# A graph-attention-LSTM kernel on one core: who loads u, and in which pieces the gated rows are asked for

## The chip, the cores and the metric

The kernel runs on one core of a Trainium2 chip. The metric is the device time of one execution in microseconds (us). The core has TensorE (PE, matmuls), VectorE (DVE), ScalarE (ACT), GpSimd (POOL) and SyncE (SP). Here SP issues nearly all plain DMAs, and GpSimd issues the indirect ones. The transfers of both run on the core's 16 DMA engines.

## The reference

N = 1250 nodes with D = 1024 features, E = 40000 edges of R = 8 relations:

```
xn = layernorm(x)
u  = sum over r of mean_r(xn[src]) @ weight[r]  + xn @ root + bias
z  = concat(u, xn) @ w_gate + b_gate
x1 = x + tanh(u)*z + xn*(1 - z) + attention(xn) @ Wo     # linear attention: elu+1 of q and k, gate sigmoid(xn Wg + bg)
x2 = x1 + lstm_step(layernorm(x1))                       # gates i, c, o from a zero state (N as one step's batch)
```

`attention` gives 1250 x 1024 rows "o", gated and normalised, which go through Wo; u goes through the upper half of w_gate.

## The kernel before

All products are in fp32, made of three passes each: a matrix is split into a high part (`aThi`, `Whi`, fp32r) and the rest (`aTlo`, `Wlo`). The nodes are cut into T = 10 tiles of 128 (the last has 98). The work of TensorE is a fixed list of **units**: a unit (kind, half h of the output columns, tile i) is 24 matmuls of 512 columns into one of three PSUM banks. The kinds run in the order Y (relations), R (root), V, K, X, G, **Q** (12 units each half, with the attention read-out beside them), **O** (o @ Wo), **C** (u @ w_gate), then the LSTM's I, T, F. `place(O_, 0, 6)` is the number of unit 6 of O, first half; below it is called O0.6. The semaphore `prod` counts finished units. Within a unit, `k` counts the eight steps of three matmuls; every engine's program walks over the same list of units and has its share of the work at a fixed unit and step. Nothing is scheduled at run time: each engine works its own list in order and waits on semaphores.

What stands around the change:

- In Q1 (second half of Q) GpSimd multiplies the attention output into `og`, which holds the gate rows (L1923; counted by `gated`). A group is tiles 0 to 2, 3 to 5, or 6 to 9. When a group's eight head pairs are done, SP stores it to DRAM, `store_o(g)` (L681, L684), and `load_o(g)` reads it back in another layout: four DMAs of 128 KB a tile, "quarters" (`load_quarters`, L576; the last tile has eight smaller ones, L578 and L579). VectorE then turns a tile in 32 x 32 blocks into `aTraw` (`turn_o`, L1225), ScalarE casts it into `aThi` (L1059), VectorE makes `aTlo` (L1219), and only then may TensorE begin unit O0.t (it waits for `o_lo`). The turns stand at Q1.9 to Q1.11 (tiles 0 to 2), O0.0 to O0.2 (3 to 5) and O0.4 to O0.7 (6 to 9), each at step 3.
- Before, all quarters of all tiles raise one semaphore, `o_in`, and `turn_o` of any tile waits until its whole group has landed. `load_o(g)` also waits until the groups in front are turned.
- u lies in DRAM (`u_d`). `load_u(t)`, on SP, reads tile t in the same quarters into `uio`. `tanh_u` (ScalarE, L1086) reads it at the units that `th_at` names: every second unit from O0.5 on. `make_th` (VectorE, L1245) then subtracts xn, which SP has loaded into `tx`, and SP stores the result (`store_th`, L713). `turn_u(t)` (VectorE) stands at O1.(t+1), for unit C0.t.
- VectorE evicts each O unit with xs (a residual that `load_xs` brings into `bias_sb`, L699), one unit later. TensorE waits with unit q until unit q-3 is evicted. SP stores the evicted tile (L617) and loads weights (L565).
- In C, GpSimd makes two products per tile (`cring`, L1928, L1929), which VectorE's eviction of a C unit waits for (L1619).

Of the kernel before, what the change touches and what calls it, by code (L numbers as in the profile page):

```python
# [14 lines left out]
N = 1250  # L15
# [3 lines left out]
T = 10  # L19
# [35 lines left out]
U_AFTER = [3, 3, 3, 4, 6, 7, 8, 9, 10, 10]  # L55
# [74 lines left out]
def place(kind, h, i, r=0):  # L130

    return POS[stage_of(kind, h, r), i]
# [47 lines left out]
TURN_O_AT |= {place(O_, 0, t - 3): t for t in range(3, 6)}  # L180
TURN_O_AT |= {place(O_, 0, t - 2): t for t in range(6, T)}
STORE_O_AT = {place(Q_, 1, 6): 0, place(Q_, 1, 10): 1, place(O_, 0, 2): 2}


LOAD_U_AT = {place(O_, 0, 2 + 2 * i): i for i in range(4)}
LOAD_U_AT |= {place(O_, 0, 9): 4}
LOAD_U_AT |= {place(O_, 1, i): 5 + i for i in range(5)}

# [24 lines left out]
def build(nc, x, src, dst, edge_type, weight, root, bias, w_gate, b_gate, Wq, Wk, Wv, Wg, bg, Wo,  # L215
          W_iT, b_i, W_oT, b_o, W_cT, b_c, out):
    with ExitStack() as ctx:
        def sem(name):
            return ctx.enter_context(nc.semaphore(name))
# [168 lines left out]
        z_in = [sem(f"z_in{i}") for i in range(2)]  # L388
        rows_st = sem("rows_st")
        x1n_st = [sem(f"x1n_st{i}") for i in range(2)]  # L390
        o_in = sem("o_in")
        edges_in, edges_made, tail_made, codes_st, samples_in = (
            sem(n) for n in ("edges_in", "edges_made", "tail_made", "codes_st", "samples_in"))
        place_const, run_made, runs_in = sem("place_const"), sem("run_made"), sem("runs_in")
# [137 lines left out]


        def th_at(q):
            t, odd = divmod(q - place(O_, 0, 5), 2)
            return t if 0 <= t < T and not odd else None


# [21 lines left out]
        def _(sp):  # L560
# [122 lines left out]
                if g == 2:  # L683
                    sp.dma_start(o_d[rows(T - 1), :], og[0:width(T - 1), T - 1, :]).then_inc(rows_st, 16)  # L684

            def load_o(g):
                sp.wait_ge(rows_st, 16 * (4 if g == 2 else g + 1))
                if g:
                    sp.wait_ge(o_turned, 3 * g)
                for t in group_tiles(g):  # L690
                    load_quarters(og[:, t, :], o_d, t, o_in)

            def load_xs(h, t):
                n = T * h + t
# [11 lines left out]
            def store_th(t):  # L706
                sp.wait_ge(th_made, t + 1)
                done = th_st[t % TH_SEMS]
                for a in range(4):
# [4 lines left out]
                    else:  # L714
# [1 line left out]
                        rest = N - t * 128 - 96  # L716
                        sp.dma_start(th_d[N - rest:N, cols],
                                     tx[32 * a + 32 - rest:32 * a + 32, t % 2, 3 * QUARTER:4 * QUARTER]).then_inc(done, 16)

            def load_u(t):  # L720
                sp.wait_ge(o_turned, U_AFTER[t])
                if t >= U_SEMS:
                    sp.wait_ge(u_in[t % U_SEMS], quarters_in(t - U_SEMS, U_SEMS))
                load_quarters(uio[t], u_d, t, u_in[t % U_SEMS])

            def load_c(n):
                h, t = divmod(n, T)
# [100 lines left out]
            for q in range(UNITS + 1):  # L828
# [4 lines left out]
                if q < UNITS:  # L833
# [34 lines left out]
                        load_xs(h, i)  # L868
                    if q in STORE_O_AT:
                        store_o(STORE_O_AT[q])  # L870
                    if q - 1 in STORE_O_AT:
                        load_o(STORE_O_AT[q - 1])
                    if q == place(O_, 0, 3):
                        load_tx(0)
                    if q == place(O_, 0, 5):
                        load_tx(1)
                    if q in LOAD_U_AT:
                        load_u(LOAD_U_AT[q])
                    if th_at(q - 2) is not None:
                        store_th(th_at(q - 2))  # L880
                    if q > place(O_, 0, 7) and th_at(q + 1) is not None:
                        load_tx(th_at(q + 1))
                    for h2 in range(2):
                        for t in range(T):
# [314 lines left out]
        def _(dve):  # L1199
# [29 lines left out]

            def turn_o(t):  # L1230
                g = min(t // 3, 2)
                dve.wait_ge(o_in, 16 * sum(quarter_transfers(p) for p in range(group_tiles(g).stop)))
                dve.wait_ge(prod, place(Q_, 1, 4 * g + 3) + 1)
                turn_quarters(og[:, t, :], t, o_turned)

# [531 lines left out]
        def _(pool):  # L1767
# [52 lines left out]
            def send_sums(h, t):  # L1820
# [2 lines left out]
                    u_d if h else ua_d, bass.IndirectOffsetOnAxis(ap=whose[:, h, t, 0:1], axis=0),  # L1823
                    U[t % 2][:, :], None, bounds_check=N - 1, oob_is_err=False).then_inc((u_st if h else ua_st)[t % 2], 16)

            def general_sums():

                pool.wait_ge(meta_done, 1)
                general = pool.value_load(meta[0:1, 0:1], min_val=0, max_val=1)
                with pool.If(general > 0):  # L1830
                    pool.wait_ge(xc_st, 16)
                    with pool.Fori(0, T * EC) as i:
                        pool.wait_ge(x_tab, i * 9 + 9)
                        pool.sem_inc(x_pass_pool, 1)
                        pool.indirect_dma_start(
                            x_inv[0:EP, 0:1], None, inv_d, bass.IndirectOffsetOnAxis(ap=x_idx[0:EP, 1:2], axis=0),
                            bounds_check=128 * B - 1, oob_is_err=False).then_inc(x_scale, 16)
                        for h in range(2):
                            if h:
                                pool.wait_ge(x_rows[0], i * 16 + 16)  # L1840
                                pool.sem_inc(x_pass_pool, 1)
                            pool.indirect_dma_start(
                                x_raw[0:EP, :].bitcast(F32), None, y_d[h],
                                bass.IndirectOffsetOnAxis(ap=x_idx[0:EP, 2 * h:2 * h + 1], axis=0),
                                bounds_check=HALF_R * N - 1, oob_is_err=False).then_inc(x_rows[h], 16)
# [70 lines left out]
            for a in range(24):  # L1916
# [4 lines left out]
                for w, t, n in ((128, 3 * g, slice(0, 3)), (width(T - 1), T - 1, slice(3, 4)))[0:2 if g == 2 else 1]:  # L1921
                    o = og[0:w, t:t + n.stop - n.start, pair * 128:(pair + 1) * 128]
                    nc.gpsimd.tensor_tensor(o, o, part[0:w, a % 2, n, :], ALU.mult).then_inc(gated, 1)  # L1923
            for n in range(2 * T):
                t = n % T
                c = cring[0:width(t), n % 3, :, :]
# [31 lines left out]
```

## Time and profile before

| what | us |
|---|---|
| median of 3 runs | 2185.07 |
| lowest and highest | 2183.94, 2188.18 |
| the profiled execution's own time | 2183.96 |
| its span in the profile | 2182.2 |
| TensorE busy | 2159.3 (99%) |
| VectorE busy | 1220.8 (56%) |
| GpSimd busy | 692.3 (32%) |
| ScalarE busy | 441.1 (20%) |

The span is the time from the first to the last instruction that the profiler saw; the profiled execution itself took 1.8 us more. Views of the profile name a group of instructions by line, engine, operation and tile. "Idle before" is the time in which an engine had nothing to do before an instruction, and what released it. Starts are in us from the span's start.

### The profile page before, as it was taken

How to read it: one execution, taken by the hardware profiler on the slowest of the kernel's cores; microseconds unless marked ns; L12 is line 12 of the kernel's file. 1: busy time of each engine (PE TensorE's matmuls, PEld its weight loads, DVE VectorE, ACT ScalarE, POOL GpSimd, SP SyncE). 2: the span in 40 equal slices, each digit the busy share in tenths (PEclk: the TensorE clock that was granted, in tenths of full speed). 3: DMA queues.
4: the chain of work that ended last, by engine and by line, in shares of the span. 5: the costliest groups of instructions: out<-in, count | busy, mean ns of one | idle time of the engine just before them, and what ended most of it. 6: DMA issues, size and time to landing. Idle time of an engine off the chain costs nothing.

```text
span 2182.2 us, 25185 instructions
## 1 busy us (share of the span) xinstructions
PE 2159.3 (99%) x9802; PEld 1745.9 (80%) x9802; DVE 1220.8 (56%) x1648; ACT 441.1 (20%) x618; POOL 692.3 (32%) x587
## 2 busy tenths in 40 slices
PE   8999999999999999999999999999998999999999
PEld 6877788888888887888778778879986888788787
DVE  6331678726666566675766577663355658534233
ACT  3221111211111111100221211112222213321121
POOL 4103002055555555544645345531210054000000
PEclk9999999999999999999999999999999999999999
DMA  7543321457788988783978788864259988603102
GB/s 254 190 132 95 108 86 49 135 175 227 249 291 280 313 304 298 241 298 113 322 243 301 264 281 301 286 199 146 80 174 269 276 278 268 177 21 128 56 33 80
DMA packets 220114, 437.59 MB, mean 201 GB/s; under 512 B 37319, under 2 KB 73620, under 8 KB 219994
## 3 DMA queue, kind: packets, MB, share of 16 engines
q1 hardware_dynamic: 156794, 250.09, 35.4%
q0 software_dynamic: 63200, 185.89, 25.4%
q8 instruction: 77, 1.26, 0.2%
q14 instruction: 43, 0.35, 0.0%
HBM read 363.07 MB, written 113.90 MB: 219 GB/s over the span
## 4 chain that ended last, share of the span: by engine, by line
PE 97%; DMA 1%; DVE 1%; SPq 1%; issue 0%; ACT 0%; DVEq 0%; ACTq 0%
PE acc L1032 90%; PE acc L1027 5%; PE agg L965 1%; PE misc L950 1%; DMA og<-o_d 0%; DMA o_d<-og 0%; SPq L576 0%; PE tp L914 0%; DVE Wlo L1209 0%; DVE aTraw L1225 0%; DMA xr<-in_x 0%; PE agg L1040 0%; PE acc L1040 0%; DVE stats L1257 0%; PE tp L922 0%
## 5 line engine op out<-in xcount | busy, mean ns | idle before, releaser
L1032 PE MATMUL acc<-Whi,aThi 128*128 128x512 f32 (+1 forms) x2872 | 1137.2, 396 | 10.1 <-DVE aTlo L1219 8.8
L1032 PE MATMUL acc<-Whi,aTlo 128*128 128x512 f32 (+1 forms) x2872 | 1132.7, 394 | 0.1
L1032 PE MATMUL acc<-Wlo,aThi 128*128 128x512 f32 (+1 forms) x2872 | 1129.4, 393 | 0.0
L1032 PEld LDWEIGHTS acc<-Whi,aThi 128*128 128x128 f32 (+1 forms) x2872 | 533.3, 186 | 142.6 <-issue 9.4
L1032 PEld LDWEIGHTS acc<-Whi,aTlo 128*128 128x128 f32 (+1 forms) x2872 | 533.2, 186 | 133.7
L1032 PEld LDWEIGHTS acc<-Wlo,aThi 128*128 128x128 f32 (+1 forms) x2872 | 534.3, 186 | 132.0
L1816 POOL DMA_INDIRECT ring<-y_d,edge x390 | 480.9, 1233 | 430.7 <-DVE U L1441 157.7
L1209 DVE TENSOR_TENSOR Wlo<-Wraw,Whi 128x1024 fp32r<-128x1024 f32 x152 | 185.7, 1225 | 317.8 <-ACT Whi L1051 287.4
L1067 ACT COPY res<-acc 128x512 f32<-128x512 f32 (+1 forms) x180 | 105.7, 587 | 833.9 <-PE acc L1032 747.0
L1441 DVE SCALAR_TENSOR_TENSOR U<-ring,edge,U 128x1024 f32<-128x1024 f32 x180 | 230.5, 1281 | 21.3 <-DMA ring<-y_d,edge 20.9
L1441 DVE SCALAR_TENSOR_TENSOR odd<-ring,edge,odd 128x1024 f32<-128x1024 f32 x170 | 217.6, 1280 | 27.2 <-DMA ring<-y_d,edge 27.0
L1051 ACT CAST Whi<-Wraw 128x1024 fp32r<-128x1024 f32 x152 | 158.9, 1047 | 172.2 <-DMA Wraw<-in_L_mix_Wg 48.9
L1571 DVE TENSOR_TENSOR res<-acc,bias_sb 128x512 f32<-128x512 f32 x99 | 68.5, 692 | 212.5 <-PE acc L1032 125.2
L1114 ACT ACTIVATE res<-res 128x512 f32<-128x512 f32 (+1 forms) x59 | 37.4, 633 | 281.6 <-DVE res L1571 281.6
L1803 POOL DMA_INDIRECT slot_d<-table,slot x20 | 21.8, 1088 | 228.1 <-DVEq L1401 222.6
L1550 DVE SCALAR_TENSOR_TENSOR res<-acc,res 128x512 f32<-128x512 f32 (+3 forms) x44 | 28.1, 638 | 100.4 <-ACT res L1080 100.4
L1928 POOL TENSOR_TENSOR cring<-cring 128x512 f32<-128x512 f32 (+1 forms) x20 | 28.3, 1417 | 165.1 <-DMA cring<-base_d 165.1
L1027 PE MATMUL acc<-aThi,Whi 128*128 128x384 f32 (+1 forms) x192 | 69.5, 362 | 0.0
L1923 POOL TENSOR_TENSOR og<-og,part 128x384 f32<-128x384 f32 (+1 forms) x32 | 27.7, 875 | 128.5 <-DVE part L1601 128.5
L1027 PE MATMUL acc<-aThi,Wlo 128*128 128x384 f32 (+1 forms) x192 | 67.6, 352 | 0.0
L1027 PE MATMUL acc<-aTlo,Whi 128*128 128x384 f32 (+1 forms) x192 | 67.6, 352 | 0.0
L1078 ACT ACTIVATE res<-acc 128x512 f32<-128x512 f32 (+3 forms) x44 | 24.4, 555 | 175.9 <-PE acc L1032 93.1
(180 smaller groups left out, 1021.4 us busy)
## 6 DMA issues: line engine op xcount, KB each, us to landing
y_d<-res SPq DMA_DIRECT2D x144, 256.0 KB
Wraw<-in_L_gnn_weight SPq DMA_DIRECT2D x64, 512.0 KB
Wraw<-in_L_gnn_w_gate SPq DMA_DIRECT2D x16, 512.0 KB
ring<-y_d,edge POOLq DMA_INDIRECT x390
xr<-in_x SPq DMA_DIRECT2D x9, 512.0 KB, 4.4
xn_d<-xnb SPq DMA_DIRECT2D x9, 512.0 KB, 5.3
xs_d<-xr SPq DMA_DIRECT2D x9, 512.0 KB, 5.4
ur_d<-res SPq DMA_DIRECT2D x18, 256.0 KB
```

The source lines that it names most:

```text
L1027: mm = nc.tensor.matmul(to, a[:, s % 2, k, cols], b[:, k, c0:c0 + w], start=start, stop=stop)
L1032: mm = nc.tensor.matmul(to, a[:, k, rows(i)], b[:, s % 2, k, :], start=start, stop=stop)
L1051: nc.scalar.copy(granule(Whi, n), granule(Wraw, n)).then_inc(w_hi, 1)
L1067: nc.scalar.copy(res[0:width(i), q % 3, :], acc[0:width(i), q % 3, :]).then_inc(evac_a, 1)
L1114: nc.scalar.activation(a, a, ACT.Tanh if kind == T_ else ACT.Sigmoid).then_inc(gate_act, 1)
L1209: nc.vector.tensor_tensor(granule(Wlo, n), granule(Wraw, n), granule(Whi, n).bitcast(F32), ALU.subtract).then_inc(w_lo, 1)
L1441: nc.vector.scalar_tensor_tensor(to, g, scale, to, ALU.mult, ALU.add).then_inc(u_acc, 1)
L1550: nc.vector.scalar_tensor_tensor(a, p, 0.0, a, ALU.max, ALU.add).then_inc(evac_v, 1)
L1571: nc.vector.tensor_tensor(to, p, bias_sb[0:w, n % 2, :], ALU.add).then_inc(evac_v, 1)
L1816: pool.indirect_dma_start(ring[:, j % RING, :], None, a, bass.IndirectOffsetOnAxis(ap=index, axis=0), bounds_check=top - 1, oob_is_err=Fal ...
L1923: nc.gpsimd.tensor_tensor(o, o, part[0:w, a % 2, n, :], ALU.mult).then_inc(gated, 1)
L1928: chain(nc.gpsimd.tensor_tensor(c[:, 1, :], c[:, 1, :], c[:, 0, :], ALU.mult))
```

## The change

- `load_u` moves from SP's program to GpSimd's, behind the gated products and ahead of the `cring` products. It waits there for `prod` to reach `LOAD_U_AT[t]`: tiles 0 to 3 at the starts of O0.3, O0.5, O0.7 and O0.9, tiles 4 to 9 at those of O1.2 to O1.7. On SP these stood at O0.2, O0.4, O0.6, O0.8, O0.9 and O1.0 to O1.4.
- `load_o` takes a tile in place of a group. There are two semaphores, `o_in[0]` and `o_in[1]`, for even and odd tiles. Tile t is asked for once tile t-2 has landed; the wait for the turns in front is gone. `turn_o(t)` waits for its own tile (and for those of its parity in front). Tiles 0 to 5 are asked for at the same units as before; of the last group, tiles 6 and 7 at O0.3, 8 at O0.4, 9 at O0.5.
- `th_at` begins at O0.6 in place of O0.5, and with it the loads of `tx` and the stores of th are a unit later.

```diff
 STORE_O_AT = {place(Q_, 1, 6): 0, place(Q_, 1, 10): 1, place(O_, 0, 2): 2}
-LOAD_U_AT = {place(O_, 0, 2 + 2 * i): i for i in range(4)}
-LOAD_U_AT |= {place(O_, 0, 9): 4}
-LOAD_U_AT |= {place(O_, 1, i): 5 + i for i in range(5)}
+LOAD_O_AT = {place(Q_, 1, 7): (0, 1, 2), place(Q_, 1, 11): (3, 4, 5), place(O_, 0, 3): (6, 7), place(O_, 0, 4): (8,),
+             place(O_, 0, 5): (9,)}
+LOAD_U_AT = [place(O_, 0, 3 + 2 * t) for t in range(4)] + [place(O_, 1, t - 2) for t in range(4, T)]
...
-        o_in = sem("o_in")
+        o_in = [sem(f"o_in{i}") for i in range(2)]
...
-            t, odd = divmod(q - place(O_, 0, 5), 2)
+            t, odd = divmod(q - place(O_, 0, 6), 2)
...
-            def load_o(g):
-                sp.wait_ge(rows_st, 16 * (4 if g == 2 else g + 1))
-                if g:
-                    sp.wait_ge(o_turned, 3 * g)
-                for t in group_tiles(g):
-                    load_quarters(og[:, t, :], o_d, t, o_in)
+            def load_o(t):
+                g = min(t // 3, 2)
+                if t == 3 * g:
+                    sp.wait_ge(rows_st, 16 * (4 if g == 2 else g + 1))
+                if t >= 2:
+                    sp.wait_ge(o_in[t % 2], quarters_in(t - 2, 2))
+                load_quarters(og[:, t, :], o_d, t, o_in[t % 2])
...
-                    if q - 1 in STORE_O_AT:
-                        load_o(STORE_O_AT[q - 1])
-                    if q == place(O_, 0, 3):
+                    for t in LOAD_O_AT.get(q, ()):
+                        load_o(t)
+                    if q == place(O_, 0, 4):
                         load_tx(0)
-                    if q == place(O_, 0, 5):
+                    if q == place(O_, 0, 6):
                         load_tx(1)
-                    if q in LOAD_U_AT:
-                        load_u(LOAD_U_AT[q])
...
             def turn_o(t):
                 g = min(t // 3, 2)
-                dve.wait_ge(o_in, 16 * sum(quarter_transfers(p) for p in range(group_tiles(g).stop)))
+                dve.wait_ge(o_in[t % 2], quarters_in(t, 2))
...
+            def load_u(t):
+                pool.wait_ge(prod, LOAD_U_AT[t])
+                pool.wait_ge(o_turned, U_AFTER[t])
+                if t >= U_SEMS:
+                    pool.wait_ge(u_in[t % U_SEMS], quarters_in(t - U_SEMS, U_SEMS))
+                for a in range(4):
...
+                        pool.dma_start(part, blocks(u_d[rows(t), cols])).then_inc(done, 16)
```

SP's list from the store of the last group (L681, L684) to its last quarters, before the change (`uio` is u's tile, `og` with [waits rows_st] the first quarter of tile 6):

```order
L681 DMA o_d<-og 128x3x1024 [waits gated]
L684 DMA o_d<-og 98x1024
L576 DMA uio_127<-u_d 32x4x256 [waits o_turned]
L576 DMA uio_127<-u_d 32x4x256 x3
L617 DMA base_d<-res 128x512 [waits evac_v]
L565 DMA Wraw<-in_L_mix_Wo 128x2x512 [waits prod]
L699 DMA bias_sb<-xs_d 128x512 [waits evac_v]
L576 DMA og<-o_d 32x4x256 [waits o_turned,rows_st]
L576 DMA og<-o_d 32x4x256 x11
L578 DMA og<-o_d 32x3x256
L579 DMA og<-o_d 32x256
```

The same stretch of SP's list with the change, from the same store to the quarters of tile 7:

```order
L681 DMA o_d<-og 128x3x1024 [waits gated]
L684 DMA o_d<-og 98x1024
L617 DMA base_d<-res 128x512 [waits evac_v]
L565 DMA Wraw<-in_L_mix_Wo 128x2x512 [waits prod]
L700 DMA bias_sb<-xs_d 128x512 [waits evac_v]
L576 DMA og<-o_d 32x4x256 [waits o_in0,rows_st]
L576 DMA og<-o_d 32x4x256 x3
L576 DMA og<-o_d 32x4x256 [waits o_in1]
L576 DMA og<-o_d 32x4x256 x3
```

The four quarters of u have left the stretch between the store and the loads. Where one wait stood ahead of 20 quarters (12 of tiles 6 to 8, 8 of tile 9), there are now two tiles, each with a wait of its own; base store, weights and xs follow before tile 8.

GpSimd's list at the end of the gated products, before:

```order
L1923 TENSOR_TENSOR og<-og,part 128x3x128 [waits g_in5,num_out]
L1923 TENSOR_TENSOR og<-og,part 98x128
L1928 TENSOR_TENSOR cring<-cring 128x512 [waits c_in0]
L1929 TENSOR_TENSOR cring<-cring 128x512 [waits pool_step]
L1928 TENSOR_TENSOR cring<-cring 128x512 [waits c_in1]
```

and with the change (`uio_127` and `uio_128` are u's tiles 0 and 1):

```order
L1931 TENSOR_TENSOR og<-og,part 98x128
L1829 DMA uio_127<-u_d 32x4x256 [waits o_turned,prod]
L1829 DMA uio_127<-u_d 32x4x256 x3
L1829 DMA uio_128<-u_d 32x4x256 [waits o_turned,prod]
L1829 DMA uio_128<-u_d 32x4x256 x3
```

The other eight tiles follow in the same way: 44 DMAs, 4 of each tile and 8 of tile 9, now stand between GpSimd's gated products and its `cring` products.

## Rows read from the trace of the kernel before

**Rows 1.** The page: span, and busy time of each engine.

```profile
span 2182.2 us, 25185 instructions
PE 2159.3 (99%) x9802; PEld 1745.9 (80%) x9802; DVE 1220.8 (56%) x1648; ACT 441.1 (20%) x618; POOL 692.3 (32%) x587
```

**Rows 2.** Waits of TensorE: waited for, us in total, times, longest.

```profile
PE acc L1032 <- DVE aTlo L1219: 8.8, 1, 8.8
PE tp L922 <- DVE xnb L1272: 7.8, 1, 7.8
PE acc L1032 <- DVE aTlo L1666: 0.7, 1, 0.7
```

**Rows 3.** The chain that ended last: start, us, what.

```profile
1624.19 10.04 DMA o_d<-og
...
1643.31 6.14 DMA og<-o_d
1649.47 1.25 DVE aTraw L1225
...
1653.20 519.00 PE acc L1032 x2232
```

**Rows 4.** Timeline of TensorE, 1643 to 1662: start, us.

```profile
1644.05 0.39 PE L1032 MATMUL acc<-Whi,aTlo 128*128 128x512 f32 x1
1653.20 0.76 PE L1032 MATMUL acc<-Whi,aThi 128*128 128x512 f32 x1 [8.76 <-DVE aTlo L1219]
...
1657.18 0.51 PE L1032 MATMUL acc<-Whi,aThi 128*128 128x512 f32 x1
1657.52 0.39 PE L1032 MATMUL acc<-Wlo,aThi 128*128 128x512 f32 x1
```

**Rows 5.** Busy time by stretch; behind POOL: PEclk, DMA share, GB/s.

```profile
1644.40:1653.20 8.80, 0.04 (x1) 0.03 (x1) 3.58 (x3) 1.97 (x2) 0.00 (x0) 0.66 1.12 270
1653.20:1659.00 5.80, 5.80 (x17) 4.62 (x18) 3.84 (x4) 1.98 (x2) 0.00 (x0) 0.64 1.10 270
```

**Rows 6.** Timeline of SP's queue, 1535 to 1800: start, us.

```profile
1571.75 0.37 SPq L681 DMA_DIRECT2D o_d<-og  x1
1577.03 7.17 SPq L576 DMA_DIRECT2D og<-o_d  x12
...
1591.95 0.38 SPq L681 DMA_DIRECT2D o_d<-og  x1
...
1607.34 5.54 SPq L576 DMA_DIRECT2D og<-o_d  x12
...
1623.72 0.43 SPq L681 DMA_DIRECT2D o_d<-og  x1
...
1634.25 5.54 SPq L576 DMA_DIRECT2D og<-o_d  x12
```

**Rows 7.** Timeline of VectorE, 1590 to 1665.

```profile
1611.62 0.66 DVE L1550 SCALAR_TENSOR_TENSOR res<-acc,res 128x482 f32<-128x482 f32 x1 [0.81 <-ACT res L1080]
1616.89 1.25 DVE L1225 STREAM_TRANSPOSE aTraw<-og 128x1024 f32<-128x1024 f32 x1 [4.62 <-DMA og<-o_d]
...
1651.83 1.23 DVE L1219 TENSOR_TENSOR aTlo<-aTraw,aThi 128x1024 fp32r<-128x1024 f32 x1
```

**Rows 8.** DMA issues of 1610 to 1660: count, KB each, median us to landing.

```profile
og<-o_d SPq DMA_DIRECT2D x19, 128.0 KB, 5.7
...
uio<-u_d SPq DMA_DIRECT2D x12, 128.0 KB, 6.9
bias_sb<-xs_d SPq DMA_DIRECT2D x5, 256.0 KB, 5.6
```

**Rows 9.** Tile uio: time from issue to landing of all of u's quarters.

```profile
DMA to landing us min/median/max: 3.1/6.3/9.7
```

**Rows 10.** Tile bias_sb, 1600 to 1730: the same for the loads of xs.

```profile
DMA to landing us min/median/max: 4.9/5.6/10.5
```

**Rows 11.** GpSimd's gathers: ns min/median/max, first and last start.

```profile
L1816 POOL DMA_INDIRECT ring<-y_d,edge x390: 984/993/3555, 470.5 to 1448.4; - x195
```

**Rows 12.** Timeline of GpSimd, 1010 to 1050: start, us.

```profile
1028.43 0.99 POOL L1816 DMA_INDIRECT ring<-ur_d,whose  x1 [0.30 <-issue]
1029.72 0.99 POOL L1816 DMA_INDIRECT ring<-y_d,edge  x1 [0.30 <-issue]
1031.01 0.99 POOL L1816 DMA_INDIRECT ring<-y_d,edge  x1 [0.30 <-issue]
1032.31 1.90 POOL L1816 DMA_INDIRECT ring<-y_d,edge  x1 [0.30 <-issue]
```

**Rows 13.** Timeline of VectorE at the same place.

```profile
1032.12 1.23 DVE L1443 TENSOR_TENSOR U<-ring,U 128x1024 f32<-128x1024 f32 x1 [7.90 <-DMA ring<-ua_d,whose]
```

**Rows 14.** Waits of VectorE, 1560 to 1800.

```profile
DVE A L1619 <- POOL cring L1929: 21.6, 9, 4.4
```

**Rows 15.** Timeline of GpSimd, 1724 to 1760.

```profile
1739.24 1.29 POOL L1928 TENSOR_TENSOR cring<-cring 128x512 f32<-128x512 f32 x1 [116.04 <-DMA cring<-base_d]
1740.62 1.29 POOL L1929 TENSOR_TENSOR cring<-cring 128x512 f32<-128x512 f32 x1
```

More of the change, by code:

```diff
@@ L718, in store_th @@
                                      tx[32 * a + 32 - rest:32 * a + 32, t % 2, 3 * QUARTER:4 * QUARTER]).then_inc(done, 16)
[L720 to L724, printed above, removed]
             def load_c(n):
@@ L870, in _ @@
                         store_o(STORE_O_AT[q])
-                    if q - 1 in STORE_O_AT:
-                        load_o(STORE_O_AT[q - 1])
-                    if q == place(O_, 0, 3):
+                    for t in LOAD_O_AT.get(q, ()):
+                        load_o(t)
+                    if q == place(O_, 0, 4):
                         load_tx(0)
-                    if q == place(O_, 0, 5):
+                    if q == place(O_, 0, 6):
                         load_tx(1)
-                    if q in LOAD_U_AT:
-                        load_u(LOAD_U_AT[q])
                     if th_at(q - 2) is not None:
                         store_th(th_at(q - 2))
-                    if q > place(O_, 0, 7) and th_at(q + 1) is not None:
+                    if q > place(O_, 0, 8) and th_at(q + 1) is not None:
                         load_tx(th_at(q + 1))
@@ L1824, in send_sums @@
                     U[t % 2][:, :], None, bounds_check=N - 1, oob_is_err=False).then_inc((u_st if h else ua_st)[t % 2], 16)
+            def load_u(t):
[4 more added lines that the diff above has]
+                for a in range(4):
+                    part = uio[t][32 * a:32 * a + 32, :].rearrange("p (m f) -> p m f", f=QUARTER)
+                    cols, done = slice(a * QUARTER, (a + 1) * QUARTER), u_in[t % U_SEMS]
+                    if t < T - 1:
+                        pool.dma_start(part, blocks(u_d[rows(t), cols])).then_inc(done, 16)
+                    else:
+                        pool.dma_start(part[:, 0:3, :], blocks(u_d[t * 128:t * 128 + 96, cols])).then_inc(done, 16)
+                        pool.dma_start(part[:, 3, :], u_d[TAIL:N, cols]).then_inc(done, 16)
             def general_sums():
@@ L1923, in _ @@
                     nc.gpsimd.tensor_tensor(o, o, part[0:w, a % 2, n, :], ALU.mult).then_inc(gated, 1)
+            for t in range(T):
+                load_u(t)
             for n in range(2 * T):
```

## The prediction

> **What bounds the kernel now.** I read the page's busy times first: TensorE works 2159.3 of 2182.2 us [rows 1], so an edit can only win what TensorE waits, or lose by making it wait. Its waits are the next view [rows 2]. Two are long: 7.8 us at the start of the program, which the change doesn't touch, and 8.8 us for one `aTlo`, once. The timeline of TensorE puts that one at 1653.20, ahead of O0.6, the first unit that needs a tile of the last group [rows 4]. The chain that ended last tells what came before it [rows 3]: the store of the last group's gated rows (10.04 us), then the quarters issued one after another, the last of them at 1643.31 and landing after 6.14 us, then VectorE's turn at 1649.47, then `aTlo`, and from 1653.20 on nothing but TensorE. All 20 quarters have to land before tile 6 may be turned, though it needs four.
>
> The stall costs more than its 8.8 us. While TensorE was idle the granted clock fell: 0.66 in the stretch of the stall and 0.64 in the one behind it [rows 5]. Matmuls there start about 0.43 us apart, the 1.2 GHz level of the two (1.2 and 2.4), and from 1657.52 on at the higher level [rows 4]. A warm matmul takes 519.00 / 2232 = 0.232 us (that stretch holds the slow ones too, which changes the third digit only) [rows 3]. The ten starts from 1653.20 to 1657.52 took 4.32 us in place of 2.32: **2.0 us** more. So the stall is worth 8.8 + 2.0 = **10.8 us**.
>
> A unit is 24 x 0.232 = 5.57 us. Counted back from 1644.4, when O0.6 could have begun [rows 4], O0.3 begins at 1627.7, O0.4 at 1633.3 and O0.5 at 1638.8; with no stall O0.7 begins at 1649.9, O1.0 at 1666.7, O1.2 at 1677.8, C0.0 at 1722.4. Against this calendar I set each part.
>
> **Part 1, groups 0 and 1.** The new wait on tile 0 ahead of tile 2 holds SP for one landing (5.7 us at most in the median of the crowded stretch [rows 8]) at Q1.7; queued behind it are xs and the second store, which was issued 7.6 us after the first loads had been issued (1577.03 + 7.17 to 1591.95) [rows 6]. Two tiles' issue (3.7 us) and a landing come to 1586.4, two more us of issue to 1588: no cost. Group 1 was asked for only at 1607.34, since `load_o(1)` waited for three turns, though its rows had been stored at 1591.95 [rows 6]. The first store landed within 1577.03 - 1571.75 = 5.3 us; the third took 10.5 with its issue [rows 3, 6]. So tile 3 can be asked for at 1597.3 to 1602.4, and is in by 1602.4 + 1.9 + 5.7 = 1610.0 at the latest. VectorE is free for its turn at 1611.62 + 0.66 = 1612.3, and began it at 1616.89, 4.62 us of which it waited for the data [rows 7]. Everything behind that turn on VectorE, the last attention part among it, moves 4.6 us ahead; GpSimd's last gated product with it; and the last store from 1623.72 to about **1619.1**, since SP's other waits there (the eviction of O0.0) hang on VectorE too.
>
> **Part 2, the last group.** The store took 10.04 us behind its second issue at 1624.19 [rows 3]. Taken as it is, it lands at 1629.6 in place of 1634.2. Tile 6: four issues of 0.46 us (5.54 / 12) [rows 6] give 1631.5, a landing of 5.7 [rows 8] gives 1637.2. From turn to finished `aTlo` it took 1649.47 to 1653.06, 3.6 us [rows 3, 7], so tile 6 is ready at **1640.8, due at 1644.4**. Tile 7 is issued by 1633.4 and lands by 1639.1, ahead of its turn in O0.5. Tile 8 waits for tile 6 (1637.2), lands at 1644.8, turn slot 1646.5 (O0.6, step 3, after the eviction). Tile 9's eight DMAs stand behind tx and xs: issued by 1645.7, landed by 1651.4, turn slot 1652. Each has 3 us or more to its own due time. Without the 4.6 us of part 1, tile 6 would be ready at 1645.4, a stall of 1.0 us. So I take the stall as gone, **-10.8 us**.
>
> What is late next: VectorE takes the eviction of a unit ahead of the turn, and it waits for xs. xs of O0.5 is issued behind tiles 6, 8 and tx at about 1641.5; with 5.6 us it lands at 1647.1, with the longest, 10.5, at 1652.0 [rows 10]. The turn of tile 8 and three more instructions of about 1.2 us come to 4.9 us, so tile 8 is ready at 1652.7 or at 1657.6; it is due at 1655.5. Cost: 0, at most 2.1 us.
>
> **Part 3, u by GpSimd.** SP loses 44 issues, some 20 us in a stretch where its queue is full. GpSimd gets them. The trace has no plain DMA of GpSimd. The nearest rows are its gathers, also 128 pieces each: 0.99 us, with 0.30 between two, so one per **1.30 us** [rows 12]; each moves four times a quarter's bytes, and the next was issued long before it had landed. The bounds are 0.99 and 3.56 us, the shortest and the longest of 390 [rows 11]. I take 1.30. The last six tiles are 28 DMAs, 36 us. One of the gathers took 1.90 us where VectorE's TENSOR_TENSOR of two SBUF tiles ran beside it [rows 12, 13]; twelve such stand in O1.2 to C0.0 (eight `aTlo`, four `Wlo`), so up to 12 x 0.9 = 11 us more: 47 us. From 1677.8 that ends at 1725. Tile 9 is turned at C0.0; VectorE may wait there some 6 us for it. That wait is covered: the eviction of C0.0 behind it is due only for C0.3, at 1739.1. GpSimd's first products for C (1.29 us each [rows 15]) need 2.7 us before that eviction as well. Hence GpSimd has until about **1735** for 28 DMAs: 57 us, or 2.05 us each. Cost 0.
>
> On that row the Trainium skill (SBUF — State Buffer, "Who interferes with whom") says that descriptor writing for GpSimd's DMAs is held up by VectorE's two-port modes and not by `tensor_tensor`. The row speaks against it: 1.90 us beside a TENSOR_TENSOR. By the page the 28 DMAs would take 36 us, by the row up to 47, and the sum is the same.
>
> **Part 4, tanh a unit later.** The last tile's tanh is at C0.4, its th is stored at C0.6, and read for C0.9: two units and more of room. `make_th` now falls on units that also have a `Wlo`: VectorE's work there is 0.69 + 1.24 + 1.2 + 1.2 + 1.2 = 5.5 us of 5.57, and 3.2 in the others. Full, but not over. In C, VectorE's evictions already trail GpSimd by 4.4 us at most [rows 14], where two units (11.1 us) would be allowed. Cost 0.
>
> **Sum.** 2183.96 (the profiled execution) - 10.8 = 2173.2. The median of the runs lies 1.1 us above that execution, so **2174.3**.
>
> **Rivals.** (a) *The wait shrinks and does not go.* The last store keeps its old time and xs or a tile lands late: 1.0 to 4 us of stall, without a lasting fall of the clock: 2175.3 to 2178.3. For it: the DMA engines are full there (share 1.10 to 1.12) [rows 5]. Against it: 512 KB of u no longer stand between store and loads.
> (b) *The change doesn't do what it says.* Part 1 gives nothing and tile 6's quarters take u's longest landing, 9.7 us [rows 9]: 1634.2 + 1.9 + 9.7 + 3.6 = 1649.4, a stall of 5.0, and the gain is 3.8 us, or 5.8 if the clock stays up: 2179.3 to 2181.3. That needs two things to go wrong.
> (c) *GpSimd becomes the bound.* One DMA costs it c us; from 2.05 us on, TensorE waits in C for 28c - 57 us, and from 2.42 on that eats the 10.8. At 3.56, the longest of the gathers [rows 11], it is 43 us: 2174.3 + 43 = **2217**. A milder case, 2.7 us, gives 2193. Against it: a median of 0.99 over 390 [rows 11]. For it: no row shows a direct DMA of GpSimd with 1 KB pieces. The Trainium skill (DMA: Bandwidth & Descriptors, "Anatomy of one DMA — SWDGE (gpsimd) path") fits 2.0 us plus bytes over 436 GB/s per DMA, an estimate of 2.3 us for a quarter. If GpSimd had to sit through that one by one, 28 of them would make 64 us, a stall of 7: 2181.3, hardly faster. The rows show issues 1.30 us apart, so the trace bears this out little.
> (d) The new order of VectorE or ScalarE makes an eviction late by over 11 us in O1 or C: 2178 to 2190; nothing shows it.
>
> **Chances.** Forecast (2172.5 to 2176) 0.78; (a) 0.09; (b) 0.04, half of it within 0.2%; (c) 0.07, of which 0.03 within 0.2% and 0.04 slower; (d) 0.02. The forecast and (a) are both faster by more than 0.2% (4.4 us, about what a measurement of this kernel can tell from no change), which with half of (b) makes 0.89; within it 0.05; slower 0.06. The range reaches from 2172.0, a run as low as the lowest of before less 10.8 with a little to spare, to 2180.0, which takes in (a) and leaves out (c): 0.87 and some room for the scatter of the medians.
>
> **What the changed profile would show.** No wait for `aTlo` near 1644 among TensorE's waits, and a granted clock of 1.00 through O0.6; L681's third issue near 1619; group 1's quarters issued from about 1600, not from 1607; VectorE's turn of tile 3 near 1612.3; GpSimd's quarters 1.3 to 2.2 us apart, the last issued before 1730; GpSimd's first `cring` product no later against C0.0 than before. I am wrong if TensorE waits in O0 for xs or `aTlo`, or in C for an eviction that hangs on `cring` or on u's tile 9.

## The result, and the profile after

| what | us |
|---|---|
| changed kernel, median of 8 runs | 2179.20 (2177.89 to 2181.62) |
| kernel before, median of 8 runs beside them | 2185.76 (2183.94 to 2188.18) |
| ratio | 0.9971, 95% interval 0.9961 to 0.9982 |
| profiled execution, and its span | 2178.97, 2177.2 |

The change is faster, by 6.6 us of the medians; the spans of the two profiled executions differ by 5.0 us (2182.2 and 2177.2). Predicted were 10.8 us and 2174.3; the time lies near the upper end of the range given, 2172.0 to 2180.0.

The waits of TensorE in 1560 to 1800 (waited for, us in total, times, longest) answer to [rows 2]; `aTlo` is L1212 now, the code stands seven lines higher:

```profile
PE acc L1025 <- DVE aTlo L1212: 4.1, 2, 3.2
```

The one stall of 8.8 us has become two of together 4.1. The timeline of TensorE (start, us, what, idle before) gives their places:

```profile
1650.83 0.48 PE L1025 MATMUL acc<-Whi,aThi 128*128 128x512 f32 x1 [0.98 <-DVE aTlo L1212]
...
1659.77 0.47 PE L1025 MATMUL acc<-Whi,aThi 128*128 128x512 f32 x1 [3.15 <-DVE aTlo L1212]
...
1661.02 0.59 PE L1025 MATMUL acc<-Whi,aTlo 128*128 128x512 f32 x1
...
1664.67 0.39 PE L1025 MATMUL acc<-Whi,aTlo 128*128 128x512 f32 x1
```

O0.6, which stood still for 8.76 us in [rows 4], now begins without a wait. O0.7 waits 0.98 us for tile 7 and O0.8 3.15 us for tile 8. After the second stall nine steps from one start to the next, 1661.02 to 1664.67, take 3.65 us where nine of 0.232 us take 2.09: 1.6 us more. The stretches (busy time of each engine, then granted clock, DMA share, GB/s) say the same, to hold against [rows 5]:

```profile
1649.00:1655.00 6.00, 5.02 (x22) 3.83 (x21) 1.81 (x2) 2.32 (x3) 2.18 (x4) 1.00 1.11 264
1655.00:1660.00 5.00, 1.85 (x9) 1.23 (x8) 4.63 (x5) 1.05 (x1) 0.00 (x0) 1.00 1.07 227
1660.00:1665.00 5.00, 5.00 (x16) 3.93 (x16) 3.41 (x5) 2.27 (x3) 0.00 (x0) 0.66 0.74 232
```

So of the 10.8 us, 4.1 + 1.6 = 5.7 stayed, and 5.1 went. The two spans differ by 5.0.

The chain that ended last (start, us, what) tells what the second stall hangs on, where [rows 3] had the quarters of tile 9:

```profile
1612.04 1.25 DVE aTraw L1218
...
1618.85 0.43 SPq L681
...
1619.33 9.78 DMA o_d<-og
1629.12 0.32 SPq L576
...
1630.43 8.31 DMA og<-o_d
1638.76 0.32 SPq L576
...
1643.24 11.06 DMA bias_sb<-xs_d
...
1655.02 1.24 DVE aTraw L1218
1656.26 1.10 DVE Wlo L1202
1657.36 1.13 DVE tx L1238
1658.49 1.15 DVE aTlo L1212
```

Down to 1638.76 it is the chain of the prediction: store, tile 6, tile 8's quarters behind it. Then it changes over to xs, the residual of O0.5. It is issued at 1643.24 and lands 11.06 us later. VectorE evicts a unit ahead of turning the next tile, so tile 8, landed by 1650.3 at the latest, lies there until xs is in. VectorE's timeline has the two places; the first is the eviction of O0.4, which holds up tile 7 and makes the 0.98 us:

```profile
1646.49 0.69 DVE L1557 TENSOR_TENSOR res<-acc,bias_sb 128x512 f32<-128x512 f32 x1 [4.13 <-DMA bias_sb<-xs_d]
1647.10 1.24 DVE L1218 STREAM_TRANSPOSE aTraw<-og 128x1024 f32<-128x1024 f32 x1
...
1654.41 0.69 DVE L1557 TENSOR_TENSOR res<-acc,bias_sb 128x512 f32<-128x512 f32 x1 [3.73 <-DMA bias_sb<-xs_d]
1655.02 1.24 DVE L1218 STREAM_TRANSPOSE aTraw<-og 128x1024 f32<-128x1024 f32 x1
```

The DMA issues of 1610 to 1660, as in [rows 8] (count, KB each, median us to landing): the gated rows and u's quarters are about as quick as before, xs takes 12.5 us where it took 5.6 (of the six loads of xs here the view has the landing of three: 5.3, 12.5 and 12.6 us; the load for O0.5 is not among them, its 11.06 us are the chain's).

```profile
bias_sb<-xs_d SPq DMA_DIRECT2D x6, 256.0 KB, 12.5
...
uio<-u_d POOLq DMA_DIRECT2D x12, 128.0 KB, 7.5
og<-o_d SPq DMA_DIRECT2D x12, 128.0 KB, 6.3
```

GpSimd's quarters: ns of one (min/median/max), first and last start:

```profile
L1829 POOL DMA_DIRECT2D uio<-u_d x36: 550/550/671, 1627.9 to 1708.0; - x36
```

### The profile page after: what moved, and what is told of

It reads as the page before. It is cut to its first block, busy times and chain, and to the rows that moved or that the text cites. A ratio compares the mean times of both kernels' runs of the same rounds, so it can differ in the third digit from the quotient of the medians.

```text
span 2177.2 us, 25191 instructions
## 1 busy us (share of the span) xinstructions
PE 2159.1 (99%) x9802; PEld 1745.7 (80%) x9802; DVE 1222.6 (56%) x1648; ACT 441.3 (20%) x618; POOL 722.5 (33%) x631
## 4 chain that ended last, share of the span: by engine, by line
PE 97%; DMA 2%; DVE 1%; SPq 0%; ACT 0%; issue 0%; DVEq 0%; ACTq 0%
PE acc L1025 90%; PE acc L1020 5%; PE agg L958 1%; PE misc L943 1%; DMA bias_sb<-xs_d 1%; DMA o_d<-og 0%; DMA og<-o_d 0%; PE tp L907 0%; DVE Wlo L1202 0%; SPq L576 0%; DMA xr<-in_x 0%; PE agg L1033 0%; PE acc L1033 0%; DVE stats L1250 0%; DVE aTraw L1218 0%
## 5 line engine op out<-in xcount | busy, mean ns | idle before, releaser
L1809 POOL DMA_INDIRECT ring<-y_d,edge x390 | 488.7, 1253 | 423.3 <-DVE U L1434 155.5
L1789 POOL DMA_INDIRECT runs<-code_d,run_row x20 | 21.1, 1052 | 101.1 <-DVEq L1290 95.3
```

What stands on the lines that cost most here:

```text
L1809: pool.indirect_dma_start(ring[:, j % RING, :], None, a, bass.IndirectOffsetOnAxis(ap=index, axis=0), bounds_check=top - 1, oob_is_err=Fal ...
```

## The experiments

Two theories stood at the start. **A**: the pieces of the gated rows carry the gain, and what is left hangs on when xs lands, since VectorE evicts before it turns. **B**: the move of u off SyncE carries much of it. Each kernel is the changed one with the edit shown, cut to what matters. Each recorded expectation names an A and a B of its own; a verdict behind it speaks of those. Every group of runs had its own runs of the kernel before; the table at the end gives the distance to those.

**Groups again, u on GpSimd kept.** All of a group is asked for at one place, counted by one semaphore, group 1 and 2 behind the turns of the one in front.

```diff
-LOAD_O_AT = {..., place(O_, 0, 3): (6, 7), place(O_, 0, 4): (8,), place(O_, 0, 5): (9,)}
+LOAD_O_AT = {..., place(O_, 0, 3): (6, 7, 8, 9)}
...
-                if t >= 2:
-                    sp.wait_ge(o_in[t % 2], quarters_in(t - 2, 2))
+                    if g:
+                        sp.wait_ge(o_turned, 3 * g)
-                load_quarters(og[:, t, :], o_d, t, o_in[t % 2])
+                load_quarters(og[:, t, :], o_d, t, o_in[0])
...
-                dve.wait_ge(o_in[t % 2], quarters_in(t, 2))
+                dve.wait_ge(o_in[0], 16 * sum(quarter_transfers(p) for p in range(group_tiles(g).stop)))
```

> The changed kernel with one part undone: the gated rows are read back by groups again, with one semaphore and the waits for the turns in front; u stays with GpSimd and tanh stays a unit later. Theory A (the pieces carry the gain): group 1 is asked for near 1607 again, the last store leaves near 1623.7, all 20 quarters must land, so TensorE waits 7 to 9 us ahead of O0.6 and about 2 us of slow matmuls follow: 2183.5 to 2186. Rival B (u leaving SP's queue carries it): half of the gain or more stays, 2182 or less.

Measured: 2186.82, ratio 1.0005 (0.9996 to 1.0014). TensorE's waits in 1560 to 1800, and two pieces of the chain:

```profile
PE acc L1024 <- DVE aTlo L1211: 10.8, 1, 10.8
```

```profile
1624.21 11.82 DMA o_d<-og
...
1645.07 6.33 DMA og<-o_d
```

The old stall is back, with 10.8 us even longer than the 8.8 of [rows 2], and the last store is at 1624.21 again. Without the pieces nothing of the gain is left, so it is theirs, and the move of u with the later tanh brings nothing by itself.

**u's quarters back on SyncE** at their old units, all else changed.

```diff
+                    if q in OLD_U_AT:
+                        t = OLD_U_AT[q]
+                        sp.wait_ge(o_turned, U_AFTER[t])
...
+                        load_quarters(uio[t], u_d, t, u_in[t % U_SEMS])
-            for t in range(T):
-                load_u(t)
```

> The changed kernel with u's quarters back on SP at their old units; the rest stays. Theory A (SP's order decides): 44 issues of 0.46 us come back into a full queue, xs of O0.4 and O0.5 are issued 2 to 4 us later than in the changed kernel, and the waits for aTlo grow from 4.1 to 6 to 8 us: 2181 to 2184. Rival B (the DMA engines are full, and who issues is all the same): 2178 to 2180, the waits as in the changed kernel.

Measured: 2176.96, ratio 0.9959 (0.9946 to 0.9973). By its median that is faster than the changed kernel, which neither theory had, but the intervals of the two overlap. The longest wait for `aTlo` in O0 is 1.6 us, and the granted clock stays at 1.00 behind it. On SyncE's queue u's first tile goes out at 1620.73, right behind the store, and not at 1627.92 as from GpSimd; the second at 1642.45, though the program names O0.4 for it (1633 to 1639): SyncE's list is in order, and in front stands the wait for tile 6.

```profile
1620.73 4.88 SPq L579 DMA_DIRECT2D uio<-u_d  x4
...
1642.45 1.86 SPq L579 DMA_DIRECT2D uio<-u_d  x4
1644.84 0.49 SPq L703 DMA_DIRECT2D bias_sb<-xs_d  x1
```

**xs first**: xs of O0.4, O0.5 and O0.6 is asked for a unit earlier, ahead of the quarters.

```diff
-                    if kind == O_ and h * T + i >= 2:
+                    if kind == O_ and h * T + i >= 2 and not (h == 0 and i in (4, 5, 6)):
                         load_xs(h, i)
+                    if kind == O_ and h == 0 and i in (3, 4, 5):
+                        load_xs(h, i + 1)
```

> The changed kernel with the xs loads of O0.4, O0.5 and O0.6 each a unit earlier on SP, ahead of the gated rows' quarters (they wait for the same evictions as before, O0.2, O0.3 and O0.4). Theory A (xs is late because it stands in SP's queue behind a wait for tile 6's landing and 8 to 16 other issues): xs of O0.5 is issued near 1635.3 in place of 1643.2 and lands by 1645; no wait for aTlo in O0, 4.1 + 1.6 = 5.7 us less than the changed kernel: 2173 to 2175. Rival B (the DMA engines are full, so what goes first makes something else late): tile 8 or 9 lands late instead, the waits stay at 3 us or more: 2177 to 2180.

Measured: 2174.06, ratio 0.9944 (0.9930 to 0.9957). xs of O0.5 is issued at 1633.92; in all of O0 no wait for `aTlo` is left, and VectorE's evictions of O0.4, O0.5 and O0.6 have no idle time ahead of them:

```profile
1633.92 0.33 SPq L700 DMA_DIRECT2D bias_sb<-xs_d  x1
```

```profile
1642.05 0.68 DVE L1559 TENSOR_TENSOR res<-acc,bias_sb 128x512 f32<-128x512 f32 x1
...
1646.15 0.68 DVE L1559 TENSOR_TENSOR res<-acc,bias_sb 128x512 f32<-128x512 f32 x1
...
1652.37 0.68 DVE L1559 TENSOR_TENSOR res<-acc,bias_sb 128x512 f32<-128x512 f32 x1
```

That is theory A with its number: xs, issued behind quarters and tx, is what the changed kernel waits for. A little of its rival is in the trace as well: VectorE's turns of tiles 8 and 9 now waited 0.35 and 0.74 us for their quarters and the eviction of O0.7 1.79 us for xs, none of which reached TensorE.

**u and tx later**: u's first four tiles at O0.6 to O0.9, tanh from O0.8, the loads of tx two units later with it (not shown).

```diff
-LOAD_U_AT = [place(O_, 0, 3 + 2 * t) for t in range(4)] + [...]
+LOAD_U_AT = [place(O_, 0, 6), place(O_, 0, 7), place(O_, 0, 8), place(O_, 0, 9)] + [...]
-            t, odd = divmod(q - place(O_, 0, 6), 2)
+            t, odd = divmod(q - place(O_, 0, 8), 2)
```

> The changed kernel with tanh two units later still (from O0.8), tx with it, and u's tiles 0 to 3 asked for at O0.6, O0.7, O0.8 and O0.9: some 1.5 MB of u and tx leave the stretch from O0.3 to O0.5. Theory B (full DMA engines make xs land late): xs of O0.5 lands in 6 to 7 us in place of 11, no wait for aTlo, 2173 to 2175. Theory A (SP's order): xs of O0.5 is still issued behind tile 6's landing; SP has four issues less ahead of it (2 us), the wait shrinks by 2 to 3 us: 2175 to 2177.5. If the work now meets the O1 units and makes evictions there late, 2179 or more.

Measured: 2183.03, ratio 0.9984 (0.9975 to 0.9993). The waits in O0 went, since xs was no longer behind u and tx, and came back in 1740 to 1900, among the units that read u and tanh's result:

```profile
PE acc L1025 <- DVE A L1612: 2.7, 3, 1.2
PE acc L1025 <- DVE A L1564: 2.1, 2, 1.9
PE acc L1025 <- DVE Wlo L1202: 1.5, 1, 1.5
PE acc L1025 <- DVE res L1612: 1.3, 2, 1.1
```

The crowd can be moved, but not far: u and what hangs on it have their own due times. u and tx were moved together, so which of them was late can't be told.

**u from GpSimd, but near SyncE's times** for the first two tiles: O0.2 and O0.6, where SyncE, with u back on it, issued them at 1620.73 and 1642.45. (Its text calls O0.6 the old unit; in the old program that was O0.4.)

```diff
-LOAD_U_AT = [place(O_, 0, 3 + 2 * t) for t in range(4)] + [...]
+LOAD_U_AT = [place(O_, 0, 2), place(O_, 0, 6), place(O_, 0, 7), place(O_, 0, 9)] + [...]
```

> The changed kernel, with u's quarters still issued by GpSimd but at the units at which SyncE used to issue them: tile 0 at O0.2, where the store of the last rows goes out and TensorE's inputs are not yet wanted, tile 1 at O0.6. It asks why giving u back to SyncE was some 2 us faster than the changed kernel. Theory A (the time of the request): u's first tile, asked for at 1627.9 in the changed kernel, shares the DMA engines with the gated rows of tiles 6 to 8 and with xs of O0.5 (11.1 us to land); asked for at 1620.7 it is out of their way. Then xs of O0.5 lands in 8 us or less, the waits for aTlo ahead of O0.7 and O0.8 shrink from 4.1 us to 1.6 or less, and the time is 2175 to 2177.5. Theory B (a second queue on the engines takes a larger share from the first, whenever it asks): u's second tile, at 1644, meets xs of O0.5 all the same, and the time stays at 2178 to 2180.

Measured: 2173.40, ratio 0.9946 (0.9933 to 0.9960), below theory A's range (2175 to 2177.5). Nothing of SyncE's program is touched. GpSimd asks for the first tile at 1622.34 and for the second at 1644.57, not at 1639.03:

```profile
1622.34 2.34 POOL L1829 DMA_DIRECT2D uio<-u_d  x4 [4.03 <-PE acc L1025]
1644.57 2.17 POOL L1829 DMA_DIRECT2D uio<-u_d  x4 [19.89 <-PE acc L1025]
```

```profile
PE acc L1025 <- DVE A L1564: 0.3, 1, 0.3
```

The second fence is all of TensorE's waits in 1560 to 1900; in O0 there is none. With GpSimd as the issuer the time is as good as any with SyncE; what differs from the changed kernel is when it asks.

**Both cures, and xs first with u early.** Edits as above, put together.

> Both edits that helped at once: xs of O0.4, O0.5 and O0.6 asked for a unit earlier, ahead of the quarters (2174.1 alone), and u's quarters back on SyncE at their old units (2177.0 alone). Theory A (both only shorten the one wait for xs ahead of O0.7 and O0.8): once xs goes first nothing is left for the second to win, and the time is that of xs first alone, 2173.5 to 2175. Theory B (GpSimd's requests cost something of their own besides, in the later windows of O1 and C): the gains add to 2171.5 to 2173.

> xs of O0.4 to O0.6 a unit earlier, and u's first tiles on GpSimd at the old units of SyncE. By theory A of the run before (one wait, one cure) 2173.5 to 2175, as with xs first alone; if the time of u's first tiles matters beside that, 2171.5 to 2173.

Measured: with u on SyncE 2176.30, ratio 0.9958 (0.9944 to 0.9971), its five runs between 2172.72 and 2177.70; with u from GpSimd near SyncE's times **2172.76**, ratio 0.9944 (0.9930 to 0.9958), its five runs within 0.7 us. The second is the best kernel of this study, though its lead over the one before it and over xs first lies within the intervals. Its chain from 1614 to 1800 is TensorE alone:

```profile
1614.36 185.69 PE acc L1027 x802
```

The first is slower than either theory had it, the second falls by its number into theory B's range, but the intervals can't tell it from xs first alone. The gains of 5.6 and 4.7 us over the changed kernel do not add: mostly they are cures of one wait. Why the first of the two scatters by 5 us is open; the one execution of it that was profiled, at 2172.72, has the same span, 2170.9, as the other.

**Tanh back at O0.5**, with the loads and stores of tx; the rest changed.

```diff
-            t, odd = divmod(q - place(O_, 0, 6), 2)
+            t, odd = divmod(q - place(O_, 0, 5), 2)
```

> The changed kernel with its last part alone undone: tanh of u, and the loads and stores of tx with it, at O0.5, O0.7, ... as before and not a unit later. The prediction set this part at nothing. Theory A (it costs and gains nothing, since ScalarE has slack there): 2178.5 to 2180. Theory B (a unit later takes tx's transfers and VectorE's copies out of the stretch in which tiles 6 to 9 are turned): undoing it makes the wait ahead of O0.7 and O0.8 longer than 4.1 us and gives 2181 to 2185.

Measured: 2180.23, ratio 0.9978 (0.9969 to 0.9987). By its size it lies between the theories, and its interval overlaps that of the changed kernel. The waits for `aTlo` are 3.2 us in all, not more than the 4.1 of the changed kernel, which speaks against theory B.

**Group 1 held again** until group 0 is turned; the semaphores by tile stay.

```diff
                 if t >= 2:
                     sp.wait_ge(o_in[t % 2], quarters_in(t - 2, 2))
+                if t == 3:
+                    sp.wait_ge(o_turned, 3)
```

> The changed kernel in which group 1 (tiles 3 to 5) waits again, as before, until the three tiles of group 0 are turned; all else of the change stays. It prices the part that the prediction made the first link of its chain. Theory A (the store of the last rows waits for the turn of tile 3, and everything to O0.7 hangs on that store): the quarters of group 1 go out near 1607 and not at 1597.7, the last store near 1623.7 and not at 1618.85, tiles 6 to 9 come some 5 us later, and the time is 2183 to 2187. Theory B (the stretch is bound by what the DMA engines have to carry from 1627 on, so an earlier store is worth little): 2179 to 2181.

Measured: 2179.76, ratio 0.9972 (0.9962 to 0.9982), the changed kernel's time. The number is theory B's, but not its reason, for the last store did not move. SyncE's queue and VectorE's turn of tile 3:

```profile
1607.12 6.30 SPq L576 DMA_DIRECT2D og<-o_d  x12
...
1618.77 0.43 SPq L681 DMA_DIRECT2D o_d<-og  x1
```

```profile
1611.96 1.23 DVE L1220 STREAM_TRANSPOSE aTraw<-og 128x1024 f32<-128x1024 f32 x1
```

The quarters of group 1 go out at 1607, as in [rows 6], and landed within 2.5 to 3.8 us, and still tile 3 is turned at 1611.96 without a wait. It needs its own four quarters now; in [rows 7] it waited 4.62 us for all twelve. So counting by tile gives the earlier store, and the earlier request adds nothing to it. Whether the earlier request would do it without the count was not run.

**The pieces alone**: the kernel before with `load_o` and `turn_o` of the changed one; u on SyncE, tanh at O0.5. This is the second experiment and the one on tanh put together.

> The kernel before with the first two parts of the change alone: group 1 not held, groups asked for tile by tile behind what has landed, the last group spread over O0.3 to O0.5. u stays on SyncE at its old units and tanh at O0.5. With the runs so far (u back on SyncE gave 2177.0, tanh back 2180.2, the changed kernel 2179.2) theory A, that the pieces are the whole gain and tanh's unit nothing, gives 2176 to 2178.5; theory B, that tanh a unit later is needed to keep tx's transfers out of tiles 6 to 9, gives 2179 to 2183.

Measured: 2177.58, ratio 0.9963 (0.9950 to 0.9976), theory A's range. Parts 3 and 4 of the change (u on GpSimd, tanh a unit later) can be left out with no loss.

**u's first tile alone earlier**, and **u's first tile a unit later.**

```diff
-LOAD_U_AT = [place(O_, 0, 3 + 2 * t) for t in range(4)] + [...]
+LOAD_U_AT = [place(O_, 0, 2)] + [place(O_, 0, 3 + 2 * t) for t in range(1, 4)] + [...]
```

(and `place(O_, 0, 4)` in the other).

> The changed kernel with one number altered: GpSimd asks for u's first tile at O0.2 (about 1622) and not at O0.3 (1627.9); all its other tiles stay where they are. The run with the first, second and third tile of u moved gave 2173.4. Theory A (the first tile alone delayed tile 6 by 1.5 us and xs of O0.5 by 4 to 5 us, because it was asked for behind the end of the store's slack and ahead of both): 2173 to 2175, no wait for aTlo longer than 1 us. Theory B (the second tile, moved from 1639.0 to 1644.6, was as much): 2176 to 2178.

> The changed kernel with u's first tile a unit later still, at O0.4 (about 1633.5, some 10 us ahead of xs of O0.5 at 1643), the other direction of the run before. Theory A (what is asked for after 1627 all lies in one full stretch, and xs of O0.5 finds the same bytes ahead of it): xs of O0.5 takes 10 to 13 us, the time is 2178 to 2181 as in the changed kernel. Theory B (the closer to xs the worse): over 13 us and 2182 or more. Theory C (only tile 6's landing counts, which it now leaves alone): 2175 to 2177.

Measured: 2178.79, ratio 0.9967 (0.9955 to 0.9979), and 2177.86, ratio 0.9962 (0.9949 to 0.9974). Wherever the first tile goes, the time stays near the changed kernel's. For the earlier one theory A falls, and 2178.79 is over B's range too; the later one lies between A's range and C's. (The executions that were profiled are not the middle ones: 2175.96, the fastest of six, and 2180.90, the slowest of five.) (Its text says that the third tile had moved too in the run before; that one stood at O0.7 in both.) The kernel with the first tile earlier and the one with u near SyncE's times (2173.40) differ in the second tile alone, asked for at 1639.11 here and at 1644.57 there:

```profile
1622.44 2.34 POOL L1829 DMA_DIRECT2D uio<-u_d  x4 [4.03 <-PE acc L1025]
1639.11 2.17 POOL L1829 DMA_DIRECT2D uio<-u_d  x4 [14.33 <-PE acc L1025]
```

```profile
PE acc L1025 <- DVE aTlo L1212: 2.4, 1, 2.4
```

With the second tile at 1639.11 SyncE issues xs of O0.5 at 1642.46, and VectorE's eviction takes it 10 us later; with it at 1644.57, behind xs and not ahead of it, xs is issued at 1641.76 and the eviction waits for TensorE only:

```profile
1652.51 0.69 DVE L1557 TENSOR_TENSOR res<-acc,bias_sb 128x512 f32<-128x512 f32 x1 [4.50 <-DMA bias_sb<-xs_d]
```

```profile
1649.90 0.69 DVE L1557 TENSOR_TENSOR res<-acc,bias_sb 128x512 f32<-128x512 f32 x1 [2.36 <-PE acc L1025]
```

So with the first tile early it is the second, 3 us ahead of the load that is due soonest, that costs some 4 us (-7.3 and -11.3; the two came in different groups of runs, and their intervals just overlap, from 0.9955 to 0.9960). That standing ahead of xs is what makes it cost is argued from two traces, and one speaks against a plain rule: with u back on SyncE the second tile went out at 1642.45, xs at 1644.84, and the eviction had it at 1652.51, 7.7 us later. The second tile hasn't been moved with the first left where the changed kernel has it, so whether the first one's place matters beside it can't be told from these runs.

All of them, with the distance to the kernel before in the same group of runs:

| kernel | median us | against before |
|---|---|---|
| groups again | 2186.82 | +0.6 |
| u and tx later | 2183.03 | -3.2 |
| tanh back at O0.5 | 2180.23 | -4.5 |
| group 1 held | 2179.76 | -6.3 |
| **changed kernel** | 2179.20 | -6.6 |
| u's first tile earlier | 2178.79 | -7.3 |
| u's first tile later | 2177.86 | -8.2 |
| pieces alone | 2177.58 | -8.5 |
| u back on SyncE | 2176.96 | -9.3 |
| xs first, u on SyncE | 2176.30 | -8.4 |
| xs first | 2174.06 | -12.2 |
| u on GpSimd near SyncE's times | 2173.40 | -11.3 |
| xs first, u near SyncE's times | 2172.76 | -12.0 |

## Why the prediction was right and wrong

**What bounds, and what the stall is worth: right.** With every wait of O0 gone (xs first, u near SyncE's times) the span is 2170.9, 11.3 us under that of before; the prediction had 10.8 for the stall and its slow matmuls. It also named what would prove it wrong, a wait of TensorE in O0 for xs or `aTlo`, and that is what came.

**Part 1: right in its times, but it needs less than the working says.** The turn of tile 3 came at 1612.04 (predicted 1612.3) and the last store at 1618.85 (1619.1). The working built this on the earlier request and on tile 3's four quarters alone, with a landing of 5.7 us from the crowded stretch; by that price a request at 1607.34 would have put tile 3 at 1614.9. But these quarters landed in 2.5 to 3.8 us, and [rows 7] show a wait for all twelve on one semaphore: with the request held back and the count by tile kept, the times are the same. The earlier request may suffice as well: in the changed kernel all twelve quarters were issued by 1605.64 and took 5.6 us at most, so they were in by 1611.3. No kernel had it without the count by tile.

**Part 2: the first half right, the term behind "What is late next" too small.** The store landed at 1629.12 (1629.6), O0.6 began on time. Tile 6 took 8.31 us to land and not 5.7, so it was in at 1638.74 and not at 1637.2; that was within its margin. It did, however, move everything behind it on SyncE's queue: xs of O0.5 went out at 1643.24 and not at 1641.5. For this the place was named in advance (VectorE evicts first and waits for xs), and priced at 0, at most 2.1 us. Tile 8 was ready at 1659.64 and not at 1652.7. Of those 6.9 us, 1.7 are the later issue, 5.5 the landing (11.06 and not 5.6), and -0.3 the eviction and the four instructions behind it. The landing of 5.6 was the median of [rows 10], and even the bound of 10.5 was under what came. In that median stand loads from all of O. The one of before that was issued next to this place took 8.4 us, and VectorE's eviction waited for it; with 8.4, tile 8 comes out at 1655.5, just at its due time (an estimate). SyncE's queue and VectorE's timeline of before:

```profile
1646.62 0.58 SPq L699 DMA_DIRECT2D bias_sb<-xs_d  x1
```

```profile
1655.14 0.69 DVE L1564 TENSOR_TENSOR res<-acc,bias_sb 128x512 f32<-128x512 f32 x1 [2.09 <-DMA bias_sb<-xs_d]
```

[Rows 10] had been taken in a kernel where xs of O0.5 was issued only behind the whole group, when TensorE stood still anyway (1643.31 is the last quarter in [rows 3]). In the changed kernel it goes out into the middle of the crowd. The crowd was there to be seen: share 1.10 to 1.12 in [rows 5]. Tile 6 landed 8.31 us after its issue behind u's first tile, and xs of O0.5 11.06 us behind tile 8, tx and u's second. The longest landing was the value to take for what is issued last there; even it would have put the stall at 2.1 us where 3.15 came.

xs of O0.4 wasn't priced at all. It was issued at 1633.78, and the eviction took it at 1646.49, which cost 0.98 us ahead of O0.7.

**The slow matmuls: wrong.** Rival (a) held a stall of up to 4 us to leave the clock alone. 3.15 us brought nine slow matmuls and 1.6 us more. Stall and clock together put the time at 2179.2, where the rival had 2175.3 to 2178.3. That is over the forecast (2172.5 to 2176) and over the rival, in the last us of the range, which had been kept as room for the scatter of the medians. That the range holds it is in part luck: no branch of the prediction gives this time.

**Part 3: no cost, as predicted, but no benefit either.** GpSimd is far from being the bound: 0.55 us per DMA, where 1.30 was taken and 0.99 was the lower bound; the 0.9 us added for each TENSOR_TENSOR beside it did not come, none took over 0.67 us; and the last quarter is out before 1716.2, where 1735 was allowed. Rival (c) did not come. But the prediction counted it as help that SyncE loses 44 issues and that 512 KB of u no longer stand between store and loads. Neither showed as a gain. The Trainium skill (DMA: Bandwidth & Descriptors, "Issuing engines are not separate DMA queues") says that starting DMAs from several engines only saves the time of the issue. The runs agree: pieces alone, with all of u on SyncE, reached -8.5 us, the same with u on GpSimd (tanh back at O0.5) -4.5; with tanh a unit later it is -9.3 and -6.6. In neither pair is GpSimd ahead; in both the intervals overlap, so that it is behind isn't shown. What the move did change was when u is asked for: the first tile 7 us later, at 1627.92, and the second 3 us sooner, at 1639.03, both into the full stretch, the first ahead of xs of O0.4 and the second ahead of xs of O0.5. With better times for these two, and GpSimd still the issuer, it is -11.3.

**Part 4: right.** Back at the old unit it is -4.5 in place of -6.6, and -8.5 in place of -9.3 with u on SyncE; both pairs have overlapping intervals.

**The sum.** 1.1 us for the median above the profiled execution was 0.2 this time. The profiled execution of before was the lowest of its eight runs, which is why the medians differ by 6.6 and the spans by 5.0.

## What to carry to other kernels

Where the DMA engines are full, as here at a share of 1.07 to 1.11, list all that is issued in the stretch, order it by its due time, and price a load by those that were issued at the same place, or by the longest landing of the trace, and not by the median of all. Look at what stands ahead of the awaited step on its engine: here a residual of 256 KB, wanted by the eviction in front, held up tiles that had landed 4 us and more before, and asking for it 9 us sooner, with its two neighbours, made -12.2 us out of -6.6. A wait on a semaphore that a group shares is a wait for the group's last member; count by member before anything is moved.

## What the runs showed of the hardware

A direct DMA of GpSimd with 128 pieces of 1 KB occupied it for 0.55 us (550 ns median of 36), four of them for 2.17 to 2.34 us; the gathers of [rows 11] took 0.99 us, and 0.30 between two. Beside VectorE's TENSOR_TENSORs none took over 0.67 us. The Trainium skill's fit for such a DMA (DMA: Bandwidth & Descriptors, "Anatomy of one DMA — SWDGE (gpsimd) path"), 2.0 us and the bytes over 436 GB/s, is no price for GpSimd's time: landings here were 3.4 to 8.9 us, and the next was issued after 0.55.

Short stalls of TensorE differed in what they did to the clock. Two executions with stalls of 3.4 and 2.4 us, the group held and u's first tile earlier, in the stretch behind the stall (x8 and x14 are the matmuls of 3 us):

```profile
1660.00:1663.00 3.00, 3.00 (x8) 2.31 (x7) 2.05 (x4) 1.32 (x2) 0.00 (x0) 0.50 0.77 237
```

```profile
1660.00:1663.00 3.00, 3.00 (x14) 2.44 (x13) 2.06 (x3) 2.49 (x3) 0.00 (x0) 1.00 0.83 254
```

Stalls of 3.15 to 3.4 us, in the changed kernel, with tanh back, with the group held and with u's first tile later, all brought matmuls at the 1.2 GHz level; those of 2.4, 1.6 and 1.4 us, with u's first tile earlier, with u back on SyncE and with the pieces alone, brought none. Each kernel has one trace for this. The count of slow matmuls differs at nearly the same stall: in the changed kernel (3.15 us) nine steps are slow and begin only at 1661.02, 1.25 us after the engine had resumed; with u's first tile later (3.26 us) twelve are, from the first one on.
